# Two tables that move single steps of a fixed schedule, constants shared by two layers, and clears moved to GpSimd

## The chip, the cores and the metric

The kernel runs on one core of a Trainium2 chip. Five engines work side by side, each through its own list of instructions in order: TensorE (PE in the profile; its weight loads are PEld), VectorE (DVE), ScalarE (ACT), GpSimd (POOL) and SyncE (SP), which here only issues DMAs. They wait for each other through semaphores. The metric is the device time of one execution in microseconds, the median of several runs.

## What is computed

Two transformer-like layers over x, 16 sequences of 512 tokens with 128 channels. Each layer normalises its input, takes a branch s and a gate g from it, and adds s * g to x.

```python
x = L0_attn_x                              # (16, 512, 128)
xn = _layernorm(x)
s = _L0_attn_ref(xn, ...)                  # recurrent branch: scan over time, sigmoid gate, projection
g = _silu(_L0_ffn_ref(xn, ...))            # dense: causal attention, 16 heads of 8, and a gated FFN of 512
                                           # sparse: 8 experts, the best 2 of each token, RMS norm
x = x + s * g
xn = _layernorm(x)
s = _L1_attn_ref(xn, ...)                  # causal attention, 8 heads, scores of 3 dimensions and a direction
g = _silu(_L1_ffn_ref(xn, ...))            # 16 experts, the best 2, with a capacity
x = x + s * g
return x
```

## The kernel before

`first_layer` and `second_layer` follow each other, each in a block of its own with a barrier between them. A "row" is one of the 16 sequences; it is kept with 128 tokens or channels on the partitions.

**The plan.** What sets the order of everything is a list of steps such as ("max", 3, 20): a name, a row (or a group of four heads, or a quad of expert tiles) and sometimes a unit. `first_plan` and `second_plan` write it: a list for one row (`SLOT`, `SLOT2`) is repeated for every row, with the routing, the scatter, the expert quads or the combination of the results merged in between by the tables of costs `FIRST_COST` and `SECOND_COST`. In the first layer `drained_in_time` then moves steps so that seven PSUM banks suffice. Each engine runs through the whole list (`run`) and issues, for each step, its own share of it, if it has one. So a step that moves in the list moves on every engine that has a part in it, SP's DMAs too. Banks are handed out in the order of the plan (`ring(7)`).

**The steps of a row.** "xnT" loads the turned normalised row (SP, L453); "qk" projects it (PE, L568); split1, split2 and split3 take the result into three bf16 parts (L1096 on VectorE waits for ScalarE's L813); "keep" stores the parts and "stacks" reads them back, spread out (SP, L466, L477); "max" units form scores (PE, L612, L617; two banks each) and VectorE takes row maxima (L1112); max_split, max_rows and max_load bring the maxima into the stacks; "exp" units form the scores again (PE, L640, L668) and ScalarE takes the exponential (L828); "values" multiplies with V (L696); "turn", "attnT" and "oproj" finish the attention. The recurrent branch runs as "mix" (GpSimd, L982 to L984), "rkvr" (three projections, PE), state1 to state5 (VectorE, with GpSimd and ScalarE; the two scans of state3 are L1227 and L1229, the quotient of state5 is L1241) and "s" (PE, L573). "h", "hT", "ffn", "ffn_down" and "pre" are the dense FFN; "pre" ends with a store on SP (L516). Of the experts, choose, rank and place work out where each token goes, "scatter" sends the tokens there by indirect DMAs (GpSimd, L970), "ld" loads a quad of four tiles and their weights (SP, L502, L508), "xe", "gu" and "dn" compute it (PE, L562, L755, L764), and "gather", combine1 to combine4, zstat, znorm, zT and zlogits combine the results and prepare the second layer.

**Names in the second layer.** L1679 is "qk", L1589 the store of its parts, L1605 the reads into the stacks, L1702 a max unit, L2008 the first operation of choose, L1624 and L1630 the load of a quad.

**The beginnings.** In each layer ScalarE issues the loads of constants first. VectorE's `set_up` clears memory (L1053: the K stacks), makes bf16 copies of the constants and works out a few small ones. The PE begins behind it (`setup_done`). In the second layer the PE's first products also wait for all of that layer's constants (L1651), while SP loads the normalised rows, the turned rows and the logits that the first layer left in memory (L1571, L1575, L1580).

Of the kernel before, what the change touches and what calls it, by code (L numbers as in the profile page):

```python
# [30 lines left out]
P = 128  # L31
# [171 lines left out]

def first_uses(step):
# [24 lines left out]
def first_layer(nc, a, x_src, x_dst, zn_dst, znT_dst, zlog_dst, xe_dram, eo_dram, unused_slots, unused_results, cleared):  # L229
# [10 lines left out]
    plan = drained_in_time(first_plan(B, H, QUADS, NF), lambda step: len(first_uses(step)), emptied_by, 7)  # L240

    with ExitStack() as ctx:
# [9 lines left out]
        ident = sb("ident", [P, P])  # L252
        identb, not_earlier, onesb = (sb(n, [P, P], BF16) for n in ("identb", "not_earlier", "onesb"))
        future_key, past_query, row_of = (sb(n, [P, 2, P], BF16) for n in ("future_key", "past_query", "row_of"))
        wq, wk, wv, wo, rk, rv, rr, ro = (sb(n, [P, P]) for n in ("wq", "wk", "wv", "wo", "rk", "rv", "rr", "ro"))
        w1, w3, w2 = sb("w1", [P, FF]), sb("w3", [P, FF]), sb("w2", [P, NF, P])
        router, next_router = sb("router", [P, E]), sb("next_router", [P, E2])
        norms = sb("norms", [P, 3, C])
        cols, omix, decay = sb("cols", [P, 5]), sb("omix", [P, 3]), sb("decay", [P, 1])
        ramp, edges, tile_at, one = sb("ramp", [P, E]), sb("edges", [P, N]), sb("tile_at", [P, 2]), sb("one", [P, 1])  # L260
# [81 lines left out]
        def in_order(name):  # L342
# [14 lines left out]
            sem(n) for n in ("weights_loaded", "decay_exp", "setup_done", "memory_set"))  # L357
        zeros_set, slots_zeroed, early_loaded = (sem(n) for n in ("zeros_set", "slots_zeroed", "early_loaded"))
# [40 lines left out]
        def run(does):  # L399
            for step in plan:  # L400
                if step[0] in does:
# [8 lines left out]
        loads += [(ramp[:], a["ramp"][:, 0, 0:E]), (edges[:], a["edges"]), (tile_at[:], a["tile_at"])]  # L410
# [4 lines left out]
                  for n, src in enumerate(("attn_norm_w", "ff_norm_w", "moe_norm_w"))]  # L415
        x_rows = x_src.rearrange("b (i p) c -> b p i c", p=P)
# [11 lines left out]
        def _(sp):  # L428
# [353 lines left out]
        def _(act):  # L782
# [3 lines left out]
            act.activation(decay[:], cols[:, 0:1], ACT.Exp).then_inc(decay_exp, 1)  # L786

# [164 lines left out]
        def _(pool):  # L952
# [19 lines left out]

            def shifted_mix(r, n):
# [68 lines left out]
            run({"zstat": next_inverse_root, "stat": inverse_root, "scatter": scatter, "mix": shifted_mix, "state3": value_terms, "state4": numerator,  # L1042
# [4 lines left out]
        def _(dve):  # L1047
# [3 lines left out]
            def set_up():  # L1051
                for n in range(2):
# [1160 lines left out]
```

## Time and profile before

| | us |
|---|---|
| median of 3 runs | 2256.69 (2253.95 to 2256.87) |
| the profiled execution | 2258.17 |
| its span, first to last instruction | 2256.3 |
| PE busy in the span | 1667.6 (74%) |
| VectorE busy | 1446.2 (64%) |
| ScalarE busy | 1049.1 (46%) |
| GpSimd busy | 939.9 (42%) |

The first layer lasts until about 1506 us and the second begins at 1514 us. A busy share is a mean over stages that differ. The time of a wait is idle time of the engine that waits; what ended it is named behind an arrow. The PE's clock is given as a share of full speed.

### The profile page before, as it was taken

What the parts mean: (1) busy time and instruction counts of PE and PEld (TensorE: products, weight loads), DVE (VectorE), ACT (ScalarE), POOL (GpSimd) and SP (SyncE); (2) the same over time, 40 slices, a digit from 0 to 9 for tenths busy, and PEclk for the clock granted to TensorE, in tenths of its full rate; (3) what the DMA queues carried; (4) which work ended last, traced back from release to release, by engine and by line L of the source; (5) the groups of instructions that cost most, each with busy time, mean ns of one, the idle gap of its engine ahead of it and who ended that gap; (6) DMA issues with size and microseconds to landing.
All of it is one profiled execution on the core that took longest, in us unless ns stands there. A gap on an engine that the chain in (4) does not pass through costs nothing. (4 is left out here: it accounts for less than half of the span.)

```text
span 2256.3 us, 41502 instructions
## 1 busy us (share of the span) xinstructions
PE 1667.6 (74%) x14712; PEld 970.8 (43%) x14712; DVE 1446.2 (64%) x2712; ACT 1049.1 (46%) x2312; POOL 939.9 (42%) x1022
## 2 busy tenths in 40 slices
PE   2747887779898896787777777414789997976873
PEld 1623443446666563343443344301234455754331
DVE  4487787748567577778687675325965654433763
ACT  3325444544655545545545545311355554533553
POOL 2114778742223225455355454430067711102776
PEclk8568999989999998888898897755578898988675
DMA  9812313244645643424434432334022256665433
GB/s 258 236 40 72 96 59 97 81 139 138 187 147 165 179 127 93 118 87 113 118 98 114 118 94 67 97 127 153 17 67 76 73 160 199 207 196 150 112 103 92
DMA packets 259654, 274.57 MB, mean 122 GB/s; under 512 B 29452, under 2 KB 221116, under 8 KB 256284
## 3 DMA queue, kind: packets, MB, share of 16 engines
q1 hardware_dynamic: 194896, 199.22, 30.0%
q0 software_dynamic: 21984, 51.94, 7.8%
q10 hardware_dynamic: 42572, 20.76, 3.3%
q8 instruction: 121, 1.98, 0.4%
q14 instruction: 81, 0.66, 0.1%
HBM read 163.88 MB, written 105.58 MB: 119 GB/s over the span
## 5 line engine op out<-in xcount | busy, mean ns | idle before, releaser
L1112 DVE TENSOR_REDUCE row_max_first<-bank_first 128x1 f32<-128x512 f32 (+3 forms) x704 | 399.0, 631 | 54.8 <-PE bank_first L617 52.4
L828 ACT ACTIVATE probs_first<-bank_first 128x512 f32<-128x512 f32 x640 | 336.6, 616 | 95.3 <-PE bank_first L668 62.0
L1983 DVE TENSOR_REDUCE row_max_second<-bank_second 128x1 f32<-128x512 f32 (+3 forms) x352 | 203.6, 633 | 129.3 <-PE bank_second L1707 128.8
L612 PE MATMUL bank_first<-k_first,q_first 64*128 64x128 bf16 (+3 forms) x1024 | 141.3, 327 | 85.9 <-DVE row_max_first L1112 54.3
L1917 POOL DMA_INDIRECT expert_in<-normed_second,slot_id_second x128 | 124.1, 969 | 167.8 <-DVE expert_id_second L2071 126.4
L640 PE MATMUL bank_first<-q_first,k_first 64*128 64x512 bf16 (+3 forms) x1024 | 138.7, 334 | 74.7 <-ACT probs_first L828 35.5
L1851 ACT ACTIVATE probs_second<-bank_second 128x512 f32<-128x512 f32 x320 | 167.3, 620 | 51.5 <-PE bank_second L1758 51.4
L696 PE MATMUL out_first<-probs_first,v_first 128*32 128x512 f32 (+3 forms) x2048 | 168.4, 473 | 3.7 <-ACT probs_first L828 3.7
L1933 POOL DMA_INDIRECT late_second<-expert_out,slot_id_second x128 | 127.9, 999 | 50.6 <-issue 39.1
L970 POOL DMA_INDIRECT expert_in<-normed_first,slot_id_first x128 | 128.3, 1003 | 40.7 <-issue 39.1
L1029 POOL DMA_INDIRECT late_first<-expert_out,slot_id_first x128 | 126.1, 985 | 40.6 <-issue 39.7
L562 PE MATMUL bank_first<-ident_first,normed_first 128*128 128x128 f32 x264 | 51.6, 333 | 113.6 <-ACT normed_first L936 64.7
L568 PE MATMUL bank_first<-hT_first,w_first 128*128 128x512 f32 x256 | 133.2, 661 | 2.5 <-ACT hT_first L790 1.4
L1922 POOL DMA_DIRECT2D expert_out<-late_second x36 | 27.2, 755 | 231.3 <-ACT late_second L1831 227.0
L617 PE MATMUL bank_first<-future_key_first,row_of_first 64*128 64x128 bf16 (+3 forms) x1408 | 110.8, 237 | 0.0
L1781 PE MATMUL out_second<-probs_second,v_second 128*32 128x512 f32 (+3 forms) x1024 | 104.1, 562 | 5.4 <-ACT probs_second L1851 5.4
L612 PEld LDWEIGHTS bank_first<-k_first,q_first 64*128 64x128 bf16 x1024 | 44.5, 97 | 147.4 <-issue 66.3
L668 PE MATMUL bank_first<-past_query_first,row_of_first 64*128 64x128 bf16 (+2 forms) x1280 | 107.8, 249 | 0.0
L1702 PE MATMUL bank_second<-k_second,q_second 24*128 24x128 bf16 (+3 forms) x512 | 76.2, 347 | 40.8 <-ACT probs_second L1851 16.7
L1018 POOL DMA_DIRECT2D expert_out<-late_first x34 | 26.8, 788 | 189.4 <-ACT late_first L790 182.2
L640 PEld LDWEIGHTS bank_first<-q_first,k_first 64*128 64x128 bf16 x1024 | 41.3, 100 | 144.4 <-issue 96.2
L696 PEld LDWEIGHTS out_first<-probs_first,v_first 128*32 128x32 f32 x2048 | 60.8, 117 | 88.5 <-issue 79.4
(296 smaller groups left out, 3654.9 us busy)
## 6 DMA issues: line engine op xcount, KB each, us to landing
normed_second<-in_moe_w SPq DMA_DIRECT2D x144, 192.0 KB, 2.8
normed_first<-in_moe_w SPq DMA_DIRECT2D x136, 192.0 KB, 2.9
qk_first<-parts_first SPq DMA_DIRECT2D x32, 384.0 KB, 3.6
q_first<-qk_first SPq DMA_DIRECT2D x96, 128.0 KB
k_first<-qk_first SPq DMA_DIRECT2D x96, 128.0 KB
expert_in<-zeros_first ACTq DMA_DIRECT2D x16, 640.0 KB, 3.9
normed_second<-expert_in SPq DMA_DIRECT2D x36, 256.0 KB, 3.1
expert_out<-late_second POOLq DMA_DIRECT2D x36, 256.0 KB, 3.8
```

The lines of the kernel that those rows point to most:

```text
L568: pe.matmul(bank.tile[:], w, src, start=True, stop=True).then_inc(bank.full, 1)
L612: pe.matmul(dst[half][:, c, 0:(i + 1) * P], q[rows, j0 + c, i * P:(i + 1) * P], k[rows, j0 + c, 0:(i + 1) * P], start=(c == 0), stop=False)
L640: pe.matmul(dst, k[rows, j, kb * P:(kb + 1) * P], q[rows, j, kb * P:T], start=first, stop=False)
L696: mm = pe.matmul(out[32 * c:32 * c + 32, kb * P:T], V[:, kb, head, :], src, start=(kb == 0 and not second_of_pair), stop=(kb == 2 and seco ...
L828: act.activation(probs[:, (5 * g + u) % UNITS, half, :], back[use].tile[:], ACT.Exp).then_inc(back[use].taken, 1)
L970: pool.indirect_dma_start(out=xe_dram, out_offset=bass.IndirectOffsetOnAxis(slot_id[:, k, n:n + 1], 0), in_=xn[:, n, :], in_offset=None).t ...
L1029: pool.indirect_dma_start(out=y[:, k, i * C:(i + 1) * C], out_offset=None, in_=eo_dram, in_offset=bass.IndirectOffsetOnAxis(slot_id[:, k, ...
L1112: dve.tensor_reduce(row_max[:, i, h0:h0 + heads], src[:, :, 0:(i + 1) * P], AX.X, ALU.max)\
L1851: act.activation(probs[:, g % 2, 2 * u + half, :], back[use].tile[:], ACT.Exp).then_inc(back[use].taken, 1)
L1917: pool.indirect_dma_start(out=xe_dram, out_offset=bass.IndirectOffsetOnAxis(slot_id[:, k, n:n + 1], 0), in_=xn[:, n, :], in_offset=None).t ...
L1933: pool.indirect_dma_start(out=y[:, r % 2, k, i * C:(i + 1) * C], out_offset=None, in_=eo_dram, in_offset=bass.IndirectOffsetOnAxis(slot_id ...
L1983: dve.tensor_reduce(row_max[:, i, h0:h0 + heads], src[:, :, 0:(i + 1) * P], AX.X, ALU.max)\
```

## The change

- Two tables, `MOVES` (181 entries, first layer) and `MOVES2` (56 entries, second layer), each entry a step and another one. `moved` takes the plan as it was and puts, entry by entry, the first step directly ahead of the second. Nothing else of the plan changes.
- Constants that both layers use (the identity and its bf16 copy, masks, ramp, edges and some others) lie in tiles that `build` makes, and are set up once. The second layer's own constants are loaded early in the first layer: ScalarE issues eight loads more, behind the first activation and ahead of its first normalisation. The second layer's ScalarE issues no loads of constants, and its `set_up` makes no copies of them.
- In the first layer GpSimd clears both K stacks and V (step "setup", behind its share of the statistics of pairs 0 and 1) in place of VectorE; SP's first reads into each stack wait for that stack's clear, and ScalarE's first draw of V for the ones in V. In the second layer GpSimd clears all three K stacks, not two.

```diff
+def moved(plan, moves):
+    plan = [step for step in plan if step[0] != "rest"]
+    for step, other in moves:
+        plan.remove(step)
+        plan.insert(plan.index(other), step)
+    return plan
...
+MOVES = [
+    (("max_load", 5), ("mix", 5, 2)), (("max", 6, 6), ("exp", 22, 2)), (("state3", 1), ("stacks", 2)),
...
-    plan = drained_in_time(first_plan(B, H, QUADS, NF), lambda step: len(first_uses(step)), emptied_by, 7)
+    plan = moved(drained_in_time(first_plan(B, H, QUADS, NF), lambda step: len(first_uses(step)), emptied_by, 7), MOVES)
...
+        next_loads = [(both[dst][:], a[src]) for dst, src in (("m4", "m4"), ("scale_dims", "scale_dims"), ("trash", "trash"),
+                                                              ("wv", "v1w"), ("o1w", "o1w"))]
+        next_loads += [(both["wqk3"][:, t, :], a[src]) for t, src in enumerate(("Wq1", "Wk1"))]
+        next_loads += [(both["scale"][:], a["scale"].to_broadcast(list(both["scale"].shape)))]
...
                 if r < 2:
-                    sp.wait_ge(setup_done, 1)
+                    sp.wait_ge(stacks_set, r + 1)
+                    sp.wait_ge(zeros_set, 1)
...
             act.activation(decay[:], cols[:, 0:1], ACT.Exp).then_inc(decay_exp, 1)
+            for dst, src in next_loads:
+                act.dma_start(dst, src).then_inc(next_loaded, 16)
...
+                else:
+                    act.wait_ge(ones_set, 2)
...
+            def set_memory():
+                for n in range(2):
+                    pool.memset(K[n][:], 1.0).then_inc(stacks_set, 1)
+                pool.memset(V[:], 0.0).then_inc(v_cleared, 1)
+                pool.wait_ge(v_cleared, 1)
+                for s in range(2):
+                    pool.memset(V[:, :, s::2, 16 * s + DV:16 * s + DV + 1], 1.0).then_inc(ones_set, 1)
...
             def set_up():
-                for n in range(2):
-                    dve.memset(K[n][:], 1.0)
...
-                dve.memset(V[:], 0.0)
...
-    plan = second_plan(B, H, QUADS)
+    plan = moved(second_plan(B, H, QUADS), MOVES2)
...
-            pe.wait_ge(weights_loaded, 16 * len(loads))
+            pe.wait_ge(next_loaded, 16 * NEXT_LOADS)
...
-            for dst, src in loads:
-                act.dma_start(dst, src).then_inc(weights_loaded, 16)
...
-            for n in range(1, 3):
+            for n in range(3):
                 clear(n)
...
-                dve.memset(K[0][:], 1.0)
-                dve.memset(onesb[:], 1.0)
-                dve.memset(one[:], 1.0)
...
-                dve.wait_ge(weights_loaded, 16 * len(loads))
-                dve.tensor_copy(identb[:], ident[:])
-                for (dst, _), (src, _) in zip(wide[0:3], loads):
-                    dve.tensor_copy(dst[:].rearrange("p s k -> p (s k)"), src)
-                dve.tensor_copy(not_earlier[:], loads[3][0])
+                dve.wait_ge(next_loaded, 16 * NEXT_LOADS)
```

What this makes of the order is shown at three places. The line numbers of the changed kernel are higher, since the tables stand ahead.

SP's DMAs around the first load of an expert quad, before (xr is a normalised row for the dense FFN; qk the parts of row 6; pre row 3):

```order
L512 DMA s_kept<-s_row_first 128x512
L460 DMA xr_first<-xn_kept 128x4x128
L466 DMA qk_first<-parts_first 128x3x512 x2
L516 DMA pre_kept<-pre_first 128x512
L502 DMA normed_first<-expert_in 128x4x128
```

and after:

```order
L586 DMA s_kept<-s_row_first 128x512
L533 DMA xr_first<-xn_kept 128x4x128
L526 DMA xnT_first<-xnT_kept 128x512
L539 DMA qk_first<-parts_first 128x3x512 x2
L576 DMA normed_first<-expert_in 128x4x128
```

The store of pre no longer stands ahead of the load of the first quad (it comes behind the loads of the first three), and the load of xnT of row 7, which stood behind them, has come ahead.

VectorE in row 1 of the first layer, from state1's last operations on (expo and k_rel are the recurrence's, split_rest is split1 of row 3's q and k), before:

```order
L1221 TENSOR_SCALAR expo_first<-k_rel_first,decay_first 128x512
L1222 TENSOR_SCALAR expo_first<-k_rel_first,cols_first 128x512
L1096 SCALAR_TENSOR_TENSOR split_rest_first<-bank_first,parts_first 128x512 x2
L1227 SCALAR_TENSOR_TENSOR q_all_first<-expo_first 128x512
L1229 SCALAR_TENSOR_TENSOR p_all_first<-expo_first,k_rel_first 128x512
L1233 TENSOR_TENSOR expo_first<-expo_first,q_all_first 128x512
```

and after:

```order
L1302 TENSOR_SCALAR expo_first<-k_rel_first,decay_first 128x512
L1303 TENSOR_SCALAR expo_first<-k_rel_first,cols_first 128x512
L1308 SCALAR_TENSOR_TENSOR q_all_first<-expo_first 128x512
L1310 SCALAR_TENSOR_TENSOR p_all_first<-expo_first,k_rel_first 128x512
L1177 SCALAR_TENSOR_TENSOR split_rest_first<-bank_first,parts_first 128x512 x2
L1314 TENSOR_TENSOR expo_first<-expo_first,q_all_first 128x512
```

The two scans of state3 have passed split1.

VectorE at the start of the second layer, from the last operation of `set_up` on (split_rest and parts are split1 and split3 of one row; top and late are choose), before:

```order
L1960 COPY wqk_second<-bank_second 128x64
L1966 SCALAR_TENSOR_TENSOR split_rest_second<-bank_second,qk_scale_second,parts_second 64x512
L1973 TENSOR_TENSOR parts_second<-split_rest_second,parts_second 64x512
L1966 SCALAR_TENSOR_TENSOR split_rest_second<-bank_second,qk_scale_second,parts_second 64x512
L1973 TENSOR_TENSOR parts_second<-split_rest_second,parts_second 64x512
L1983 TENSOR_REDUCE row_max_second<-bank_second 128x1 x16
```

and after:

```order
L2039 COPY wqk_second<-bank_second 128x64
L2045 SCALAR_TENSOR_TENSOR split_rest_second<-bank_second,qk_scale_second,parts_second 64x512
L2052 TENSOR_TENSOR parts_second<-split_rest_second,parts_second 64x512
L2087 TENSOR_REDUCE top_second<-late_second 128x64
L2089 TENSOR_TENSOR late_second<-late_second,top_second 128x1024
L2090 TENSOR_TENSOR late_second<-late_second,top_second 128x1024
L2045 SCALAR_TENSOR_TENSOR split_rest_second<-bank_second,qk_scale_second,parts_second 64x512
L2052 TENSOR_TENSOR parts_second<-split_rest_second,parts_second 64x512
L2062 TENSOR_REDUCE row_max_second<-bank_second 128x1 x16
```

The three operations of the first part of choose stand ahead of row 1's split and of row 0's maxima, where they stood behind both.

## Rows read from the trace of the kernel before

**Rows 1.** Busy time by stretch: window, length, engines' busy us (instructions), clock, DMA share, GB/s.

```profile
150.00:500.00 350.00, 269.46 (x2620) 148.59 (x2619) 255.36 (x411) 171.87 (x367) 224.31 (x220) 0.89 0.30 89
```

**Rows 2.** Timeline of the beginning: start, us, engine, line, operation [idle before, releaser].

```profile
7.83 0.46 ACTq L784 DMA_DIRECT2D tile_at_first<-in_tile_at  x1
...
11.92 3.47 DVE L1053 MEMSET k_first<- 128x4096 bf16 x1 [0.80 <-issue]
...
13.49 2.02 ACT L795 ACTIVATE normed_first<-normed_first,bias_first,rstd_first 128x128 f32<-128x128 f32 x5
...
23.02 5.93 SPq L439 DMA_DIRECT2D xn_kept<-normed_first  x2
...
23.80 1.97 PE L562 MATMUL bank_first<-ident_first,normed_first 128*128 128x128 f32 x8 [23.80 <-DVE decay_first L1073]
...
37.40 2.08 PE L568 MATMUL bank_first<-xnT_first,wq_first 128*128 128x512 f32 x2 [11.64 <-DMA xnT_first<-xnT_kept]
```

**Rows 3.** Timeline: "s" of rows 0, 1, 9, "rkvr" of row 3, VectorE in row 1.

```profile
172.83 2.07 PE L573 MATMUL bank_first<-ro_first,rwkvT_first 128*128 128x128 f32 x8 [3.70 <-DVE rwkvT_first L1241]
...
215.40 1.29 DVE L1096 SCALAR_TENSOR_TENSOR split_rest_first<-bank_first,parts_first 128x512 f32<-128x512 f32 x2 [5.61 <-ACT parts_first L813]
...
227.20 2.08 PE L573 MATMUL bank_first<-ro_first,rwkvT_first 128*128 128x128 f32 x8 [3.42 <-DVE rwkvT_first L1241]
...
351.93 2.07 PE L568 MATMUL bank_first<-mix_first,rr_first 128*128 128x512 f32 x2 [3.19 <-POOL mix_first L984]
...
873.50 2.08 PE L573 MATMUL bank_first<-ro_first,rwkvT_first 128*128 128x128 f32 x8 [3.63 <-DVE rwkvT_first L1241]
```

**Rows 4.** Timeline around the first load of expert weights.

```profile
455.09 1.26 POOL L984 TENSOR_TENSOR mix_first<-mix_first,mix_part_first 128x512 f32<-128x512 f32 x1
...
468.48 0.95 POOL L970 DMA_INDIRECT expert_in<-normed_first,slot_id_first  x1 [0.30 <-issue]
...
474.55 0.38 SPq L502 DMA_DIRECT2D normed_first<-expert_in  x1
...
482.55 1.11 PE L562 MATMUL bank_first<-ident_first,normed_first 128*128 128x128 f32 x4 [10.27 <-DMA normed_first<-in_moe_w]
...
490.57 2.36 PE L696 MATMUL out_first<-probs_first,v_first 128*32 128x512 f32 x32
...
498.46 2.07 PE L568 MATMUL bank_first<-xnT_first,wq_first 128*128 128x512 f32 x2 [3.65 <-DMA xnT_first<-xnT_kept]
```

**Rows 5.** Waits of SP from 455 to 500 us: total, times, longest.

```profile
SPq L516 <- POOL pre_first L1014: 19.0, 1, 19.0
```

**Rows 6.** Timeline: two later loads of expert weights, quads 11 and 28.

```profile
601.79 1.12 PE L562 MATMUL bank_first<-ident_first,normed_first 128*128 128x128 f32 x4 [6.98 <-DMA normed_first<-in_moe_w]
...
783.07 1.11 PE L562 MATMUL bank_first<-ident_first,normed_first 128*128 128x128 f32 x4 [4.36 <-DMA normed_first<-in_moe_w]
```

**Rows 7.** Timeline of the start of the second layer.

```profile
1517.72 7.80 SPq L1571 DMA_DIRECT2D turned_second<-next_turned  x2
...
1533.02 3.31 PE L1679 MATMUL bank_second<-turned_second,wqk_second 128*64 128x512 f32 x4 [0.32 <-DVE wqk_second L1960]
...
1538.05 0.69 SPq L1589 DMA_DIRECT2D qk_second<-parts_second  x1
...
1543.20 1.49 SPq L1605 DMA_DIRECT2D q_second<-qk_second  x2
...
1566.81 1.21 DVE L2008 TENSOR_REDUCE top_second<-late_second 128x64 f32<-128x1024 f32 x1
```

**Rows 8.** Busy time by stretch at the start of the second layer, columns as in rows 1.

```profile
1535.00:1540.00 5.00, 1.33 (x2) 0.01 (x1) 2.64 (x4) 2.51 (x4) 0.00 (x0) 0.84 1.05 387
...
1580.00:1590.00 10.00, 5.79 (x46) 1.67 (x46) 9.86 (x10) 5.44 (x10) 0.00 (x0) 0.50 0.07 23
```

**Rows 9.** Waits of SP from 1820 to 2068 us, the longest of five.

```profile
SPq L1605 <- DMA qk_second<-parts_second: 10.9, 3, 4.9
```

**Rows 10.** Waits of the PE from 150 to 500 us, the one for the maxima's banks.

```profile
PE bank_first L612 <- DVE row_max_first L1112: 14.9, 31, 0.7
```

More of the change, by code:

```diff
@@ L226, in emptied_by, with first_layer @@
     return (later, step[1]) if later else None
[L229 removed]
+def first_layer(nc, a, x_src, x_dst, zn_dst, znT_dst, zlog_dst, xe_dram, eo_dram, unused_slots, unused_results, cleared, both, next_loaded):
     B, T, C = x_src.shape
@@ L1040, in next_inverse_root @@
                 pool.tensor_scalar(zbias[:, r % 2], zmean, -1.0, 0.0, ALU.mult, ALU.add).then_inc(zrstd_ready, 1)
-            run({"zstat": next_inverse_root, "stat": inverse_root, "scatter": scatter, "mix": shifted_mix, "state3": value_terms, "state4": numerator,
+            run({"zstat": next_inverse_root, "setup": set_memory, "stat": inverse_root, "scatter": scatter, "mix": shifted_mix, "state3": value_terms, "state4": numerator,
                  "oproj": lambda r: root(0, r), "h": residual, "ffn_down": lambda r: root(1, r), "pre": add_ffn,
@@ L1408, in second_plan, with second_layer @@
     return order
-def second_layer(nc, a, x_src, zn_src, znT_src, zlog_src, x_dst, xe_dram, eo_dram, cleared, clearing, capacity):
+def second_layer(nc, a, x_src, zn_src, znT_src, zlog_src, x_dst, xe_dram, eo_dram, cleared, clearing, capacity, both, next_loaded):
     B, T, C = x_src.shape
@@ L2133, in build @@
     xe0_dram, eo0_dram = (nc.dram_tensor(n, [slots0, P], F32, kind="Internal").ap() for n in ("expert_in0", "expert_out0"))
-    with nc.semaphore("cleared") as cleared:
+    with ExitStack() as ctx:
+        cleared, next_loaded = (ctx.enter_context(nc.semaphore(n)) for n in ("cleared", "next_loaded"))
+        both = {name: ctx.enter_context(nc.sbuf_tensor(f"{name}_both", shape, dt)) for name, shape, dt in (
+            ("ident", [P, P], F32), ("identb", [P, P], BF16), ("not_earlier", [P, P], BF16), ("onesb", [P, P], BF16),
+            ("future_key", [P, 2, P], BF16), ("past_query", [P, 2, P], BF16), ("row_of", [P, 2, P], BF16),
+            ("ramp", [P, experts], F32), ("edges", [P, B * T // P], F32), ("tile_at", [P, 2], F32), ("one", [P, 1], F32),
+            ("trash", [P, 1], F32), ("router", [P, experts], F32), ("wv", [P, P], F32), ("o1w", [P, P], F32),
+            ("m4", [24, 32], F32), ("wqk3", [24, 2, P], F32), ("scale", [64, 1], F32), ("scale_dims", [64, 2], F32))}
         zn, znT = (nc.dram_tensor(n, [B, P, T], F32, kind="Internal").ap() for n in ("next_normed", "next_turned"))
@@ L2137, in build @@
         first_layer(nc, a, a["x"], between, zn, znT, zlog, xe0_dram, eo0_dram, xe_dram.rearrange("(b p r) c -> b p (r c)", b=B, p=P),
-                    eo_dram[4 * P * quads:], cleared)
-        second_layer(nc, a, between, zn, znT, zlog, out, xe_dram, eo_dram, cleared, 16 * (B + 1), capacity)
+                    eo_dram[4 * P * quads:], cleared, both, next_loaded)
+        second_layer(nc, a, between, zn, znT, zlog, out, xe_dram, eo_dram, cleared, 16 * (B + 1), capacity, both, next_loaded)
 def mask_rows(square):
```

125 lines of the change are left out of this document (93 added, 32 removed).

## The prediction

> **What bounds the kernel now.** I read the stages by busy time first, then what the PE (TensorE) waits for, and last the queues that those waits lead to. From 150 to 500 us the PE is busy for 269 of 350 us and no other engine for more than 255 [rows 1]: its instructions stand in a fixed order, so a step whose operand is late holds up all that is behind it, and the PE's waits there are time of the kernel, unless the next thing is late as well. Five views then show where steps are held up: the beginning [rows 2], three steps "s" and one "rkvr" that the PE reaches too early [rows 3], the first load of expert weights [rows 4, 5], two later ones [rows 6], and the change of layer [rows 7, 8]. In the second layer's expert stage it is the DMA queue of SP that sets the pace: from 1820 to 2068 us, 248 us long, the longest total that it waits for anything is 10.9 us [rows 9]; the rest of the time it issues or moves on to the next issue. A step moved on the PE buys nothing there.
>
> **The beginning.** VectorE's clearing of the two K stacks (the first at 11.92 us, 3.47 us) and of V stands before the setup that the PE waits for until 23.80 us [rows 2]. On GpSimd it leaves that path; without it the setup would end about 9 us earlier (two clears and V, with the gaps between). But ScalarE now issues eight more loads before it normalises the first pair: 8 x 0.46 us, the price of the last early load, is 3.7 us. It began at 13.49 us [rows 2], so it begins at about 17.2 and, at 0.4 us a block, has eight blocks done at 20.5: the first transposes come 3.3 us earlier, not 9. Behind them the PE still waits for a row of xnT to come back from memory (11.64 us, until 37.40), and SP gets to the stores that lead to it only after the loads of x, at 23.02 us [rows 2]. I take 5 us for the whole beginning, since the normalisation of pair 2 now also stands ahead of the wait for "qk"; the bounds are 0 (DMA alone sets it) and 9. GpSimd's clearing delays only its own work for pair 2; at VectorE's 3.47 us a stack and less for V it is over by 23 us.
>
> **Steps s and rkvr.** The PE waits 3.70, 3.42 and 3.63 us for the product of the recurrent branch before "s" of rows 0, 1 and 9 [rows 3], 10.75 us together. "s" of row 0 moves behind twelve maximum units. For rows 1 and 9 it is VectorE that changes: there split1 had waited 5.61 us for ScalarE with the two scans of state3 behind it [rows 3], though their operands had been there; they now stand ahead of it, in idle time, and the branch gets ready up to 4.6 us sooner. So all of 10.75 us goes. The wait of "rkvr" in row 3 for GpSimd's mix, 3.19 us [rows 3], is filled by the exponential units that now stand before it. The same holds for row 2, which I leave out.
>
> **The first expert load.** The PE waits 10.27 us at 482.55 for the first expert weights [rows 4]. SP had stood 19.0 us at the store of "pre" of row 3 [rows 5] and issued the load of the tile at 474.55. It could not have been much earlier: GpSimd's last scatter went out at 468.48, and the load waits for all of them. The change takes both away. "ld" of quads 0 to 2 stands ahead of that store, and the two mixes that GpSimd did just before the last eight scatters (three operations each, the last of the first one 1.26 us at 455.09 [rows 4]; 5.5 us in all) stand behind them. The scatters end some 5.5 us sooner and the load goes out with their landing, 2 to 3 us behind: 8.3 us earlier in sum, of 10.27. Then xnT of row 7 is loaded before the expert loads and not after three of them, which takes away the 3.65 us at 498.46 [rows 4].
>
> **Two other expert loads** [rows 6]. The waits of 6.98 and 4.36 us stay, but steps are put in front: a values step (2.36 us of the PE where one ran alone [rows 4]) and an exponential unit (1.0 us, estimated as half of two projections of 2.07 us) for the first, and the same with a maximum unit beside them for the second: 3.4 and, with 0.3 us of the last wait kept, 3.6 us.
>
> Named waits of the first layer: 10.75 + 3.19 + 8.3 + 3.65 + 3.4 + 3.6 = 32.9 us. A wait that goes is not all gain: VectorE is busy for 255 of the same 350 us [rows 1] and is the next to be late. I take two thirds, **22 us**; bounds 10 and 33.
>
> **The change of layer.** Before, the first product of the second layer waits for seventeen constants and starts at 1533.02 [rows 7]. After, they are in place, and VectorE has two clears less; the product can start as soon as the first turned row has landed, about 1517. That looks like 16 us. What follows is the store of the three parts at 1538.05, whose first reader is issued at 1543.20 [rows 7]. In 1535 to 1540 the DMA engines are at 1.05 of their time, 387 GB/s [rows 8]: they are still busy with the 8.5 MB of normalised and turned rows. SP issues the last of these until 1525.5 (1517.72 + 7.80) [rows 7], so the store cannot be issued before that, and then stands behind them in the same queue. If it still lands when they end, the gain is the transfer time of the constants alone, 0.7 MB at 387 GB/s, 2 us, and the shorter landing, in sum 2.7; if it gets its share at once, it lands by 1529 and the gain is 14. I take 2.7: the store before took 5.15 us to land and be followed, so it was already held up.
>
> The Trainium skill, DMA: Bandwidth & Descriptors, section "Queues, rings and completion order", says that each DMA engine takes turns between the queues that have work, and takes the descriptors of one queue in ring order. By that rule the constants on ScalarE's queue could pass SP's backlog but the store on SP's own cannot, which is the 2.7 us end; without it, the 14 us end. The trace can show only that the store was slow.
>
> Beside this, the first part of the routing, choose 0, moves into that idle time. Its three operations of 1.2 us (the first at 1566.81 [rows 7]) lay in a stretch where VectorE is busy for 9.86 of 10 us [rows 8] and the PE waits for it: 3.7 us. place 3 moves ahead of two maximum steps, but the tokens' scatter that it starts is not what the expert loads wait for (SP comes to them behind the stacks of row 10): 0. Together **6.4 us**, bounds 3 and 18.
>
> **All the rest.** Some 200 other moves are over one to five places, nearly all between a maximum or exponential unit and its neighbour, or pull the end of the first layer's rows apart from the last combinations. I can name no row for each. Where they act on the expert stage of layer two they are worth 0 [rows 9]. At the end of the first layer h of row 15 no longer waits behind the gathered row 13 on VectorE. I take 8 us for all, bounds -15 (slower) and 25.
>
> **Sum.** 5 + 22 + 6.4 + 8 = 41.4 us. The profiled execution took 2258.17 us, with a span of 2256.3 and 1.9 us around it, 1.5 above the median of the three runs (2256.69). 2258.2 - 41.4 = 2216.8, and against the median 2215.3. I predict 2215.
>
> **Rivals.** (a) *The waits are taken up again, and the DMA engines hide both starts.* Of the named waits only the first expert load stays gained and is given back at the next load, the PE being held by VectorE's or ScalarE's units; then the beginning's lower bound 0, the change of layer 2.7 and little else remain: about 2253. For it: only 15 or so of the steps that moved stand at a wait of over 1 us. Against it: the waits in rows 3 to 5 lie on an engine that is behind nothing else. 7%.
> (b) *Units of one kind are bunched, and the PE runs out of banks.* There are seven PSUM banks; a maximum unit takes two, which VectorE has to empty. Where two or three units are now adjacent, the PE must wait for a bank as it does 31 times for 14.9 us in 150 to 500 us, 0.48 us each [rows 10]. If more than 86 of the 200 neighbour moves add one such wait (41.4 / 0.48), the gain is gone; with 150 of them the time is 2215 + 72 = 2287. For it: the moves put "max" units directly together in many rows. Against it: as many pull them apart, and a bank's wait is often in place of another. 8%.
> (c) *The store passes the backlog* in the change of layer: 11 us more than forecast, 2204. By the rule of the Trainium skill on ring order named above, it does not. 12%.
> (d) *The small moves do as well for the other rows as the named ones here*: the second part of the first layer holds a third of the first table's moves. If they give 4 us in each of its six rows, as much as one "s" did, the time is 2215 - 25 = 2190. 20%.
> The forecast itself, within about 12 us: 53%.
>
> **How the numbers follow.** The likeliest case gives 2215. The range of eight in ten must take in (c) and (d) and the worse half of the unknown terms: named waits at 10 and the rest at 0 give 2215 + 12 + 8 = 2235, and with the start at 0, 2240. I set 2186 to 2244. Measurement tells 0.2%, 4.5 us, from no change. Slower by more is (b), 8%; within is (a), 7%; faster is the rest, 85%.
>
> **What would show it.** In the profile after, the first transposes of the PE should stand near 20.5 us and the first "qk" near 33; no wait of over 1 us should stand before "s" of rows 0, 1 and 9; the first expert weights should be waited for by 2 us, not 10; the store of the second layer's first parts should be issued about 11 us after that layer's first DMA, not 24, but its readers only some 3 us sooner against that DMA; the expert stage of the second layer should last as long as before (248 us). It is wrong if waits for row_max or probs have grown by what these lost, or if the first row of max units in the second layer starts 10 us sooner.

## The result, and the profile after

| | before | after |
|---|---|---|
| median, us | 2255.43 (2253.95 to 2256.87) | 2182.52 (2178.36 to 2188.97) |
| the profiled execution | 2258.17 | 2186.22 |
| its span | 2256.3 | 2184.4 |
| PE busy in the span | 1667.6 | 1643.5 |
| PE idle in the span | 588.7 | 540.9 |
| clock granted to the PE, mean | 0.824 | 0.836 |

The ratio is 0.9664 (95%: 0.9641 to 0.9687): 73 us faster in the medians, where 41 were forecast, and just outside the range (2186 to 2244). Of the 71.9 us of span, 47.8 are idle time of the PE and 24.1 are busy time, though it issues the same matmuls: they ran faster.

Matching each step of the plan in the two traces shows where the time went (times are those at which the PE starts the step):

| stretch, up to | reached before, us | reached after, us | gained in it, us |
|---|---|---|---|
| first product of q and k | 37.4 | 40.6 | -3.2 |
| row 0's maxima turned | 148.9 | 146.8 | 5.3 |
| output projection of row 4 (oproj) | 539.7 | 502.8 | 34.8 |
| last expert quad (dn) | 843.5 | 793.7 | 12.9 |
| ffn_down of row 15 | 1452.4 | 1392.4 | 10.2 |
| first maxima of the second layer | 1552.8 | 1491.1 | 1.7 |
| the end | 2256.3 | 2184.4 | 10.2 |

The beginning, from the timeline of the changed kernel, answers to [rows 2]:

```profile
13.29 6.96 POOL L1053 MEMSET k_first<- 128x4096 bf16 x2
...
14.01 8.07 DVE L1148 CAST identb_both<-ident_both 128x128 bf16<-128x128 f32 x1 [2.34 <-DMA tile_at_both<-in_tile_at]
...
14.15 8.06 DVE L1150 CAST future_key_both<-probs_first 128x256 bf16<-128x256 f32 x1
...
18.26 0.49 ACT L871 ACTIVATE normed_first<-normed_first,bias_first,rstd_first 128x128 f32<-128x128 f32 x1 [4.05 <-issue]
...
20.20 1.80 POOL L1054 MEMSET v_first<- 128x2048 f32 x1
...
23.02 1.97 PE L636 MATMUL bank_first<-ident_both,normed_first 128*128 128x128 f32 x8 [23.02 <-DVE decay_first L1154]
...
25.45 3.63 SPq L517 DMA_DIRECT2D xnT_kept<-late_first  x2
...
35.28 0.32 SPq L526 DMA_DIRECT2D xnT_first<-xnT_kept  x1
...
40.60 2.07 PE L642 MATMUL bank_first<-xnT_first,wq_first 128*128 128x512 f32 x2 [11.59 <-DMA xnT_first<-xnT_kept]
```

ScalarE's first normalisation came late as forecast (18.3), but VectorE's setup was over only 0.8 us sooner: two casts that took 0.22 and 0.28 us each before now take 8 us, and end when GpSimd's last large clear (20.20 + 1.80) does. The turned row is stored 3.5 us sooner than before (25.45 against 28.99) and is back 3.2 us later (40.60 against 37.40).

"s" and the first expert load, same view, answer to [rows 3] and [rows 4]:

```profile
178.47 1.16 PE L647 MATMUL bank_first<-ro_first,rwkvT_first 128*128 128x128 f32 x8
...
211.66 1.16 PE L647 MATMUL bank_first<-ro_first,rwkvT_first 128*128 128x128 f32 x8 [0.38 <-DVE rwkvT_first L1322]
...
276.20 2.08 PE L647 MATMUL bank_first<-ro_first,rwkvT_first 128*128 128x128 f32 x8 [5.76 <-DVE rwkvT_first L1322]
...
343.18 2.08 PE L647 MATMUL bank_first<-ro_first,rwkvT_first 128*128 128x128 f32 x8 [6.07 <-DVE rwkvT_first L1322]
...
445.26 0.36 SPq L576 DMA_DIRECT2D normed_first<-expert_in  x1
...
453.04 0.65 PE L636 MATMUL bank_first<-ident_both,normed_first 128*128 128x128 f32 x4 [0.23 <-DMA normed_first<-in_moe_w]
...
459.08 0.85 PE L636 MATMUL bank_first<-ident_both,normed_first 128*128 128x128 f32 x4 [2.50 <-DMA normed_first<-in_moe_w]
...
826.51 2.08 PE L647 MATMUL bank_first<-ro_first,rwkvT_first 128*128 128x128 f32 x8 [5.09 <-DVE rwkvT_first L1322]
```

The waits of rows 0 and 1 and of the first expert load are gone, but for 0.38 and 0.23 us; those of rows 2 and 3 have grown (3.20 and 1.62 us before), and row 9 waits 5.09 us where it was to wait for nothing. Look at the second number, too: the same eight matmuls take 2.08 us behind the three long waits shown here, as they do in [rows 3], and 1.16 us in rows 0 and 1. The windows over "s" of row 0 and of row 2 (columns as in [rows 1]) show the granted clock, 1.00 in the one and 0.50 in the other, that is 2.4 and 1.2 GHz:

```profile
178.40:179.70 1.30, 1.30 (x18) 1.10 (x14) 1.30 (x4) 0.03 (x1) 0.00 (x0) 1.00 0.02 3
...
276.20:278.30 2.10, 2.10 (x10) 1.88 (x12) 1.96 (x4) 0.00 (x0) 1.74 (x2) 0.50 0.10 31
```

So these waits cost more than their own length.

The change of layer, answering to [rows 7]:

```profile
1457.61 1.94 PE L1767 MATMUL bank_second<-turned_second,wqk_second 128*64 128x512 f32 x2 [1.77 <-DMA turned_second<-next_turned]
...
1464.80 7.36 SPq L1677 DMA_DIRECT2D qk_second<-parts_second  x1
...
1481.44 1.50 SPq L1693 DMA_DIRECT2D q_second<-qk_second  x2
...
1491.07 0.60 PE L1790 MATMUL bank_second<-k_second,q_second 24*128 24x512 bf16 x2 [27.51 <-DMA k_second<-qk_second]
```

The layer's first DMA is at 1454.78 now (1514.03 before). The store is issued 10 us behind it, not 24, its own issue takes 7.36 us, and its first reader comes 26.7 us behind, where it was 29.2: the forecast store behind the backlog. From the issue to 1479 us, 2739 packets are moved and none of 1 KB, the size of the store's; its 192 packets come in the next 3 us (224 less 32), when the loads end:

```profile
DMA packets 2739, 5.51 MB, mean 388 GB/s; under 512 B 48, under 2 KB 48, under 8 KB 2739
...
DMA packets 393, 0.54 MB, mean 181 GB/s; under 512 B 32, under 2 KB 224, under 8 KB 393
```

### The profile page after: what moved, and what is told of

It is laid out like the page before. It is cut to its first block and busy times, and to the rows that moved or that the text cites. A ratio compares the mean times of both kernels' runs of the same rounds, so it can differ in the third digit from the quotient of the medians.

```text
span 2184.4 us, 41484 instructions
## 1 busy us (share of the span) xinstructions
PE 1643.5 (75%) x14710; PEld 963.9 (44%) x14712; DVE 1446.2 (66%) x2699; ACT 1050.7 (48%) x2312; POOL 948.2 (43%) x1028
## 5 line engine op out<-in xcount | busy, mean ns | idle before, releaser
L1936 ACT ACTIVATE probs_second<-bank_second 128x512 f32<-128x512 f32 x320 | 167.4, 610 | 40.6 <-PE bank_second L1846 39.9
L1048 POOL DMA_INDIRECT expert_in<-normed_first,slot_id_first x128 | 129.3, 1010 | 40.6 <-issue 39.3
L636 PE MATMUL bank_first<-ident_both,normed_first 128*128 128x128 f32 x264 | 50.9, 332 | 96.5 <-ACT normed_first L1014 61.5
L691 PE MATMUL bank_first<-future_key_both,row_of_both 64*128 64x128 bf16 (+3 forms) x1408 | 110.1, 235 | 0.0
L742 PE MATMUL bank_first<-past_query_both,row_of_both 64*128 64x128 bf16 (+2 forms) x1280 | 104.7, 243 | 0.0
L1869 PE MATMUL out_second<-probs_second,v_second 128*32 128x512 f32 (+3 forms) x1024 | 99.0, 538 | 6.1 <-ACT probs_second L1936 6.1
L2167 DVE SCALAR_TENSOR_TENSOR normed_second<-normed_second,bank_second 128x512 f32<-128x512 f32 x36 | 24.7, 687 | 115.6 <-ACT normed_second L1959 115.6
L1090 POOL TENSOR_SCALAR root_row_first<-ssum_first 128x4 f32<-128x4 f32 x48 | 12.2, 255 | 204.6 <-ACT sq_first L959 203.5
```

Source lines behind the costliest of these rows:

```text
L1048: pool.indirect_dma_start(out=xe_dram, out_offset=bass.IndirectOffsetOnAxis(slot_id[:, k, n:n + 1], 0), in_=xn[:, n, :], in_offset=None).t ...
L1869: mm = pe.matmul(bank.tile[32 * c:32 * c + 32, kb * P:T], V[:, kb, 4 * (g % G) + c, :], src, start=(kb == 0), stop=(kb == 2), skip_group_c ...
L1936: act.activation(probs[:, g % 2, 2 * u + half, :], back[use].tile[:], ACT.Exp).then_inc(back[use].taken, 1)
```

## The experiments

**1. The parts of the change.** Two theories for what exceeded the forecast: the named waits give more than two thirds of their length (the clock), or the small moves, taken together, give far more than 8 us. Four kernels take the change apart. Shared constants, early loads and clears alone:

```diff
+MOVES = []
+MOVES2 = []
```

> Both tables empty: only the shared constants, the early loads and GpSimd's clears are left of the change. By the prediction this part is worth 5 us at the beginning and 2.7 us at the change of layer: some 2248 us. The rival reads the trace after: the first product of q and k started 3 us later there than before, so the beginning gives nothing or takes 3 us, and 2.5 us come at the change of layer: 2253 to 2257 us.

Measured: 1.0014 (0.9996 to 1.0032), against the 0.9966 of the forecast's 7.7 us. This part brings nothing, or costs some 3 us. The second layer's table taken away:

```diff
+MOVES2 = []
```

> The second layer's table is empty, the first layer's as in the change. By the prediction the second table brings 3.7 us (choose 0) and nothing in the expert stage: 2186 us against the 2182.5 of the change. The rival: the 10 us that the aligned traces show between the first maxima of the second layer and its end come from this table: 2192 us.

Measured: 0.9717 (0.968 to 0.9755), so the second table is worth 0.0053, 12 us (with some 10 us of uncertainty), as the rival had it. Only the entries for rows 0 to 6:

```diff
+MOVES = MOVES[:83]
...
+MOVES2 = []
```

> Only the first 83 entries of the first layer's table (rows 0 to 6), second table empty. In the aligned traces the change is 34 to 37 us ahead at the first experts (520 us). If each stage keeps what its own entries gain, this kernel comes to 2256 - 35 - 2 = 2219 us with little more after 540 us. The rival: being early is given back later, where the next thing is late (the two thirds of the prediction), and 2228 us or more is left.

Measured: 0.9821 (0.9791 to 0.9851), 40 us faster than before. Its trace is 36 us ahead at the output projection of row 4 and 34 at the end: what is gained early is kept. And the moves that the prediction names:

```diff
+MOVES = [(("max", 1, 1), ("s", 0)), (("state3", 0), ("stacks", 1)), (("state3", 1), ("stacks", 2)), (("s", 0), ("exp", 2, 4)),
...
+         (("xnT", 7), ("ffn_down", 3)), (("pre", 3), ("exp", 19, 4)), (("mix", 5, 1), ("max_split", 5)),
...
+         (("xe", 28), ("dn", 27)), (("exp", 28, 2), ("state3", 7))]
+MOVES2 = []
```

> Only the 17 moves that the prediction names (s of rows 0, 1, 9, rkvr of row 3, the first expert load with xnT of row 7, quads 11 and 28), second table empty. By the prediction these are worth 22 us (bounds 10 and 33): with the constants 2225 to 2235 us. If the waits that they take away cost as much again in the clock that falls behind them, 40 us: 2212 us. If the gain of the change lies in its many small moves, 15 us or less: 2240 us.

Measured: 0.9851 (0.9823 to 0.988), 0.0163 below the kernel without tables: 37 us where 22 were forecast. Both theories hold a part. How the 37 us arise is seen in the stretch from row 0's maxima to the output projection of row 4, which holds five of the named waits. Busy time by stretch, columns as in [rows 1]; without tables:

```profile
149.90:543.50 393.60, 306.47 (x2970) 173.59 (x2971) 288.19 (x457) 195.13 (x408) 231.85 (x225) 0.89 0.32 95
```

and with the named moves:

```profile
150.00:517.10 367.10, 294.93 (x2971) 168.10 (x2972) 287.49 (x457) 193.60 (x408) 233.37 (x225) 0.92 0.35 102
```

26.5 us shorter. Idle time of the PE (length less busy) falls from 87.1 to 72.2, by 15.0 us; the forecast for these five waits was two thirds of 3.70 + 3.42 + 3.19 + 8.3 + 3.65, 14.8 us. The other 11.5 us are busy time, of the same matmuls, at a clock of 0.92 and not 0.89. This term of the sum was not in the prediction at all. Over the whole kernel the named moves take away 25.0 us of idle and 15.3 us of busy time (spans 2260.3 and 2220.0 us, PE busy 1675.4 and 1660.1).

**2. The clock by itself.** Here the waits of "s" stay, and the PE multiplies constants in them (kernel before, "s" of rows 0, 1, 2, 4 and 9):

```diff
+                if r in (0, 1, 2, 4, 9):
+                    front[("s", r)].claim(pe, ("s", r))
+                    for n in (512, 256):
+                        pe.matmul(front[("s", r)].tile[:, 0:n], wq[:], w1[:, 0:n], start=True, stop=True)
                 pe.wait_ge(rwkv_ready, r + 1)
...
```

> The kernel before with two matmuls more ahead of s of rows 0, 1, 2, 4 and 9: the PE multiplies constants into the bank that s will overwrite while it waits for the recurrent branch (3.2 to 4.4 us), so that the wait stays as long but the PE is not idle in it. If the half clock that the trace shows behind these five waits (6.8 us each for four of them, PE busy for 4.5 to 5.9 us in it) comes from the idle time, it goes, and the kernel is 10 to 12 us faster: 2244 us. If only the wait itself costs, nothing changes or the added matmuls cost a little: 2255 to 2258 us.

Measured: 0.998 (0.9963 to 0.9997), 4.5 us faster (1 to 8) for more work: a gain as the clock theory has it, at half the size. Its timeline at row 0, and the window over "s" before and here:

```profile
170.92 1.56 PE L719 MATMUL bank_first<-w_first,wq_first 128*128 128x512 f32 x4
...
174.28 1.16 PE L574 MATMUL bank_first<-ro_first,rwkvT_first 128*128 128x128 f32 x8 [1.80 <-DVE rwkvT_first L1246]
```

```profile
172.90:174.90 2.00, 2.00 (x10) 1.78 (x12) 1.20 (x2) 0.00 (x0) 1.69 (x2) 0.50 0.00 0
...
174.30:175.40 1.10, 1.10 (x10) 0.98 (x12) 1.10 (x2) 0.00 (x0) 1.05 (x1) 1.00 0.00 0
```

"s" of row 0 still waits, and takes 1.16 us at a granted clock of 1.00 where it took 2.07 at 0.50. The Trainium skill, TensorE: Matmul & The Clock Gate, section "What's actually happening", says that the array is throttled by default and that activity releases it; that matmuls without any use keep the clock up here agrees. From row 0's maxima to the output projection of row 3 the kernel is 4.9 us quicker than before (291.7 against 296.6 us). But the first expert weights are there at 482.40, as at 482.55 before [rows 4], and the PE waits as long for them (10.37 us). The lead was lost on the way, at the next steps of the dense FFN, before and here:

```profile
453.71 0.66 PE L562 MATMUL bank_first<-ident_first,tok_first 128*128 128x128 f32 x4 [0.52 <-POOL tok_first L1010]
...
455.37 5.39 PE L568 MATMUL bank_first<-hT_first,w_first 128*128 128x512 f32 x12
```

```profile
452.33 0.66 PE L562 MATMUL bank_first<-ident_first,tok_first 128*128 128x128 f32 x4 [2.62 <-POOL tok_first L1015]
...
454.49 6.36 PE L568 MATMUL bank_first<-hT_first,w_first 128*128 128x512 f32 x12
```

The PE waits 2.62 us for GpSimd, not 0.52, and the twelve matmuls behind that take 6.36 us, not 5.39: an engine that has not moved takes a lead back, and the wait for it has its price in the clock again.

**3. The beginning.** Does GpSimd's clear hold the casts?

```diff
             def set_memory():
+                pool.wait_ge(setup_done, 1)
```

> The changed kernel, with GpSimd waiting for VectorE's setup before it clears the stacks. If GpSimd's clear of K (6.96 us) is what held VectorE's two casts for 8.07 us, these take 0.3 us here, the setup is over at 15 us, and the PE's first transposes wait for ScalarE's normalisation alone: 20 to 21 us in place of 23.0. For the whole, 0 to 3 us less than the changed kernel, since the row that comes back from memory is late by the DMA traffic anyway. If the casts were waiting for something else, they keep their 8 us and the time is the same.

```profile
13.93 0.23 DVE L1149 CAST identb_both<-ident_both 128x128 bf16<-128x128 f32 x1 [3.02 <-DMA tile_at_both<-in_tile_at]
...
15.09 6.96 POOL L1054 MEMSET k_first<- 128x4096 bf16 x2 [2.07 <-DVE decay_first L1155]
...
21.52 1.94 PE L636 MATMUL bank_first<-ident_both,normed_first 128*128 128x128 f32 x8 [21.52 <-ACT normed_first L871]
...
41.07 1.22 PE L642 MATMUL bank_first<-xnT_first,wq_first 128*128 128x512 f32 x1 [11.97 <-DMA xnT_first<-xnT_kept]
```

It does: 8.07 becomes 0.23 us. The first transposes now wait for ScalarE, 1.5 us sooner, and the first product is no sooner; the whole is the same (0.9683, 0.9661 to 0.9705). What holds the first product, then? The DMA traffic, by the next kernel, which has the late clear too:

```diff
+            for step, behind in ([(("x", n), ("xnT", 0)) for n in range(B // 2 - 1, 3, -1)]
+                                 + [(("norm", n), ("stacks", 0)) for n in range(3, -1, -1)]):
+                order.remove(step)
+                order.insert(order.index(behind) + 1, step)
...
+            def clear_slots():
...
+                if r == B - 1:
+                    clear_slots()
```

> The changed kernel with its beginning rid of traffic: SP loads x of pairs 4 to 7 behind the first turned row, stores the normalised pairs 0 to 3 behind the first stacks, ScalarE fills the expert slots with zeros after the last turned row (idle DMA engines at 105 to 150 us) and not in between, and GpSimd clears behind the setup. If the DMA traffic sets the beginning, as the rows of the change suggest (the first turned row is stored at 25.5 and read back only at 40.6 us), the first product of q and k comes at 30 to 33 us, and the kernel is 8 to 20 us faster: 2165 to 2175 us. If the PE at half clock and VectorE's maxima set the first 150 us anyway, 0 to 4 us.

```profile
24.82 0.81 SPq L517 DMA_DIRECT2D xnT_kept<-late_first  x2
...
26.86 0.32 SPq L526 DMA_DIRECT2D xnT_first<-xnT_kept  x1
...
29.56 2.07 PE L647 MATMUL bank_first<-xnT_first,wq_first 128*128 128x512 f32 x2 [1.13 <-DMA xnT_first<-xnT_kept]
```

The store lands within 2 us and not 10, and the first product comes at 29.56 in place of 40.60. The kernel moves SP's loads and stores and ScalarE's clears of the expert slots alike, so it does not tell which of the two queues held the row; in the changed kernel SP's took 58.1% of the DMA engines' time from 22 to 36 us and ScalarE's 56.7%, before 71.5% and 30.3%. Measured: 0.9629 (0.9605 to 0.9654), 0.0035 or 8 us below the change, barely clear of the noise; in the matched steps it is still 14 us ahead at the last expert quad, where two traces with the same first layer can lie 5 us apart (793.3 in store_first, 788.8 in spread).

**4. The change of layer.** Behind what does the store of the first parts stand?

```diff
-            sp.wait_ge(cleared, clearing)
...
-            for n in range(2, len(turned_parts)):
-                load_turned(n)
+            def load_rest():
...
+                if r == 1:
+                    load_rest()
```

> The changed kernel, with SP issuing the loads of the normalised rows and of the turned rows 4 to 15 of the second layer behind the first two rows' stacks and not ahead of them. If the store of the first parts is held by these loads in SP's queue (it was issued at 1464.80 in the changed kernel and its first reader only at 1481.44), its reader is issued some 5 us behind it and the first maxima come 11 to 13 us sooner: 2170 us. If the loads then hold up the stacks of rows 1 and 2 as much, 0 to 3 us are left: 2180 us.

Measured: 0.9631 (0.9608 to 0.9653). The first maxima come 15.8 us sooner against the layer's first DMA, and 9.1 us of that are lost by the time row 1's maxima are turned (1544.50 us in the change, 1540.75 here). SP's queue in that kernel shows the cause:

```profile
1486.03 2.28 SPq L1670 DMA_DIRECT2D normed_second<-next_normed  x2
1488.36 5.62 SPq L1659 DMA_DIRECT2D turned_second<-next_turned  x2
1494.33 5.16 SPq L1702 DMA_DIRECT2D max_second<-maxT_second  x1
1508.60 0.56 SPq L1706 DMA_DIRECT2D q_second<-max_second  x2
```

Now the store of the row maxima stands behind the same loads. With the loads where SP's queue is idle (normalised rows behind row 0's maxima, turned rows behind row 2's stacks):

```diff
...
+                if r == 0:
+                    load_normed()
...
+                if r == 2:
+                    for n in range(2, len(turned_parts)):
+                        load_turned(n)
```

> The changed kernel, with the loads of the normalised rows behind the first row's maxima (read back at some 1508 us) and those of the turned rows 4 to 15 behind the third row's stacks, where SP's queue stands idle. In the run with both behind the second row's stacks, the first maxima came 15.8 us sooner, and 9.8 of it were lost by rank and row 1, since the store of the maxima stood behind the same loads. If a store waits for what is ahead of it in its queue, the 15.8 us stay here: 2167 to 2170 us. If they are lost to another cause (the routing on VectorE, which is busy there), 5 us stay, as there: 2178 us.

Measured: 0.9596 (0.9575 to 0.9617), 15 us below the change; when row 1's maxima are turned it is still 16.1 us ahead, so all is kept. The store and its reader:

```profile
1458.59 0.68 SPq L1677 DMA_DIRECT2D qk_second<-parts_second  x1
...
1461.43 1.51 SPq L1693 DMA_DIRECT2D q_second<-qk_second  x2
...
1470.95 0.61 PE L1795 MATMUL bank_second<-k_second,q_second 24*128 24x512 bf16 x2 [10.53 <-DMA k_second<-qk_second]
```

2.8 us from issue to reader, in place of 16.6. So this store does wait for what is ahead of it in its queue, and the prediction's choice of the 2.7 us end was right. The Trainium skill, DMA: Bandwidth & Descriptors, section "Queues, rings and completion order", says that each DMA engine takes the descriptors of one queue in ring order; the store's packets, which move when the loads end, agree.

**5. The small moves.** Entries that move a maximum or exponential unit, taken away:

```diff
+MOVES = [m for m in MOVES if m[0][0] not in ("max", "exp")]
+MOVES2 = [m for m in MOVES2 if m[0][0] not in ("max", "exp")]
```

> The changed kernel without the entries of both tables that move a maximum or an exponential unit (72 of 181 and 39 of 56); the others stay. By the prediction these moves are worth little each and next to nothing together: 2183 to 2188 us. If the small moves are where the gain beyond the named waits lies (about 30 us of the first table and 12 of the second), most of it goes: 2205 to 2220 us.

Measured: 0.9764 (0.974 to 0.9788), 0.0100 or 23 us above the change. Next, the 44 of them that put a unit directly ahead of the next one of its kind, and then the other 67 (the lines for `MOVES2` are the same):

```diff
+MOVES = [m for m in MOVES if not (m[0][0] in ("max", "exp") and m[1][0] == m[0][0] and m[1][:-1] == m[0][:-1])]
...
```

> The changed kernel without the 44 entries (32 and 12) that put a maximum or exponential unit directly ahead of the next unit of the same row or group, so that two units of one kind stand together. By the prediction's rival of bunched units each costs a wait for a bank (0.48 us), and this kernel is up to 20 us faster than the change: 2163 us. If they pay because what stood between two units gets ahead of both, it is slower: with half of the 22.6 us of all unit moves, 2193 us.

```diff
+MOVES = [m for m in MOVES if m[0][0] not in ("max", "exp") or (m[0][0] in ("max", "exp") and m[1][0] == m[0][0] and m[1][:-1] == m[0][:-1])]
...
```

> The complement: the unit moves that stay are those 44; the 67 that put a unit ahead of a step of another kind are left out. If these fill waits with units, as the named ones did, they carry most of the 22.6 us: 2195 to 2203 us. If the bunched ones carry them, 2183 to 2188 us.

Measured: 0.9721 (0.9693 to 0.9749) and 0.9713 (0.9685 to 0.9741). Taking away either kind costs some 11 to 13 us; neither carries the 23 alone, and bunching pays. What the PE waits for VectorE at the maxima's banks of the first layer, over the whole trace (total, times, longest), before:

```profile
PE bank_first L612 <- DVE row_max_first L1112: 54.3, 64, 3.5
```

after the change:

```profile
PE bank_first L686 <- DVE row_max_first L1193: 54.0, 60, 3.8
```

and without the bunching moves:

```profile
PE bank_first L688 <- DVE row_max_first L1195: 58.2, 67, 4.3
```

So the rival of bunched units, each waiting for a bank, doesn't take place. In the second layer such waits grew at the maximum units, from 7.5 to 13.1 us, and fell as much at the exponential units, from 17.0 to 11.3. In the second layer only the choose and place moves were left:

```diff
+MOVES2 = [m for m in MOVES2 if m[0][0] in ("choose", "place")]
```

> The changed kernel with only the choose and place moves left in the second layer's table (4 of 56). By the prediction these alone were worth 3.7 us, the other 52 nothing: 2183 us as the change, and 4 us less than without any second table (ratio 0.9717 there). If the other entries bring the 12 us, the ratio stays at 0.97 to 0.972: 2190 us.

Measured: 0.9707 (0.968 to 0.9734), not to be told from 0.9717 without any second table. The forecast 3.7 us aren't there; the other 52 entries bring some 10. One place where they arise is the first maxima of row 13. The wait there is 17.6 us in first_table and 16.6 in choose_only; before and after the change (the PE's timeline of each) it is:

```profile
2086.13 0.61 PE L1702 MATMUL bank_second<-k_second,q_second 24*128 24x512 bf16 x2 [16.70 <-ACT probs_second L1851]
```

```profile
2015.93 0.61 PE L1790 MATMUL bank_second<-k_second,q_second 24*128 24x512 bf16 x2 [10.20 <-ACT probs_second L1936]
```

**6. A version that beats both:** the changed kernel with the spread loads and the relieved beginning.

> Both: the spread loads of the second layer and the beginning rid of traffic. They lie 1400 us apart and should add up: 2150 to 2160 us if each does what its own expectation says, 2175 us if neither does.

Measured: 0.9535 (0.9509 to 0.956), 2150.46 us median: 29 us below the change. The two add up: 15 us for the spread loads, and for the beginning 8 by the ratios and 14 by the matched steps.

## Why the prediction was wrong, by its steps

| step | forecast, us | measured, us | from |
|---|---|---|---|
| the beginning, and the transfer at the change of layer | 5 + 2.7 | -3 (-7 to 1) | no_tables |
| named waits of the first layer | 22 (10 to 33) | 37 | named_moves less no_tables |
| choose 0 | 3.7 | 2, not told from 0 | choose_only less first_table |
| all the rest, first table | 8 for both tables (-15 to 25) | 30 | first_table less named_moves |
| all the rest, second table | | 10 | change less choose_only |

Measured values are differences of ratios times 2255 us; those between two kernels carry 8 to 11 us of uncertainty each. Two terms were too small, by 15 and 32 us; two others came out smaller than forecast, by 11 and 2 us, and hid part of that.

- **Failed: the named waits at two thirds of their length.** They are worth 37 us and not 22. The two thirds held for the idle time (15.0 against 14.8 us in 150 to 540 us): "s" of rows 2 and 3 took some of it back, with waits of 4.20 and 6.55 us under the named moves and 2.97 and 3.75 without tables. What was missing is the clock, a term that the prediction put at nothing: the same matmuls took 11.5 us less there. The clue was in [rows 3]: "s" takes 2.07 us in every row that shows a wait, and the clock of 0.89 stood in [rows 1].
- **Failed: all the rest at 8 us.** It is about 40. The unit moves of both tables carry 23 us, in two halves by kind; five of them are among the 17 named entries, so their share of the 40 is not known exactly. The rival (d) gave it 4 us in each of six rows of the second part; the matched steps show 10.2 us in the seven rows behind the last expert quad, and more before it and in the second layer. Which single entries bring it wasn't tried, so the cause of this part stays open.
- **Failed: the beginning at 5 us.** It lost 3.2 us up to the first product, outside the bounds of 0 to 9. GpSimd's clears weren't free (the casts), and behind them the DMA traffic held the row's way back. The rest of row 0 made up 5.3 us, by the tables for the most part: without them it is 1.2 us.
- **Failed: choose 0.** Its three operations did move into the idle time, and the PE's wait at rank 0 fell from 2.37 to 0.33 us; but a maximum unit of row 1, which the table puts ahead of rank 0, waits 3.47 us, where the first one behind it had waited 0.41. The window that the 3.7 us were read from, 1580 to 1590, lies behind the three operations (1566.81 to 1570.41).
- **Right: the first expert load.** Its wait fell from 10.27 to 0.23 us, where 2 us were forecast; 2.50 us came back at the second tile. xnT of row 7 waits no more.
- **Half right: s.** Rows 0 and 1 lost their waits, row 9 did not, and rows 2 and 3 got longer ones. In row 9 the scans of state3 did move, but VectorE's last product then waits for GpSimd, which has eight gathers to issue first (812.41 to 823.03 us):

```profile
825.77 0.69 DVE L1322 TENSOR_TENSOR rwkvT_first<-rwkvT_first,k_rel_first 128x512 f32<-128x512 f32 x1 [5.16 <-POOL rwkvT_first L1086]
```

- **Half right: the two other expert loads.** Of the wait at quad 11 (6.98 us), 5.95 is left, where 3.6 was forecast (4.26 with the named moves alone); of that at quad 28 (4.36 us) 0.88, where 0.8 was.
- **Right: the store behind the backlog,** by which the layer's first maxima gained 2.3 us without tables and 1.7 with them (from ffn_down of row 15 on), where 2.7 were forecast; the expert stage of the second layer (228.4 us from the first to the last quad before, 226.4 after); and that waits for row maxima would not grow (in sum they did not).

## What to carry to other kernels

Price a wait of the PE by its length and by what runs behind it: compare the duration of the same matmuls behind a wait and elsewhere (here 2.07 and 1.16 us), and add the difference until the clock is back. Sum up many small moves by a run, or give them a range as wide as the largest named term; here they brought as much as the named ones. Before a DMA that is on the critical path, look at what its queue has taken already, also after the loads in front have been moved: store_first gave back 9.1 of 15.8 us at the next store.

## What the runs showed of the hardware

- Clears by GpSimd held up VectorE's casts from f32 to bf16 completely: 8.07 us beside them, 0.23 us without. VectorE's batch-norm statistics beside the same clear were not held (1.65 us at 15.06 in clear_late, as before). The Trainium skill, SBUF — State Buffer, section "SBUF: two separate sides", says that the two engines share a pair of ports as an exclusive lock for the whole instruction, and that only VectorE's two-port modes and some operations with two inputs ask for it. That the cast was blocked agrees; but it waited through three clears, from 13.29 to 22.00 us, and not through one.
- An issue itself can stall: the store at the change of layer took 7.36 us to issue behind the loads, and 0.68 us without them.
